# The first expert product as one plain fp32 matmul in place of three products of high and low parts

### Which function is being tuned?

```python
E, K, CAP = 64, 6, 128
scores = softmax(xf @ gate_w.T)
_, idx = top_k(scores + gate_b, K)
weights = take_along_axis(scores, idx, axis=1)
...
xb = zeros((E, CAP, D)).at[se, pos].set(xf[tok], mode='drop')
h = silu(einsum('ecd,eid->eci', xb, w1)) * einsum('ecd,eid->eci', xb, w3)
yb = einsum('eci,edi->ecd', h, w2)
...
y = zeros_like(xf).at[tok].add(contrib * wf[:, None])
z = silu(xf @ ws1.T) * (xf @ ws3.T) @ ws2.T
return (y + z).reshape(shape)
```

### What does the change do?

The gathered rows, evicted from the transpose by ScalarE, go into an fp32 buffer, and the first product is one plain fp32 matmul per half that reads this buffer and the weights as they were loaded. The rounding of the weights on ScalarE, and the two subtractions on VectorE, are gone, with their semaphores. TensorE waits for the eviction and for the weights' load. Before VectorE stores a half of the next slots, it waits itself for the gathers that read the old ones.

```diff
+        xbT = [reg2.cut([P, DC, CAP]) for _ in range(2)]
...
 # TensorE
-                    need(pe, s_xbl, e - 1)
+                    need(pe, s_xbT, e - 1)
...
-                    pe.wait_ge(s_xbl, n + 1)
-                    pe.wait_ge(s_w1l, n + 1)
+                    pe.wait_ge(s_xbT, n + 1)
+                    pe.wait_ge(s_w13[m], 4 * (n - m) + 16)
                     need(pe, s_eh, n - 1)
                     for c in range(DC):
-                        mm = product(ps[:, 2 + m % 2, 0:2 * EI], (xbT_h[m % 2][:, c, :], xbT_l[m % 2][:, c, :]),
-                                     (w13_h[m % 2][:, c, :], w13_l[m][:, c, :]), c == 0, c == 1)
+                        mm = nc.tensor.matmul(ps[:, 2 + m % 2, 0:2 * EI], xbT[m % 2][:, c, :], w13[m][:, c, :],
+                                              start=(c == 0), stop=(c == 1))
 # ScalarE
-                    nc.scalar.activation(xbT_h[k % 2], ps[:, k % 2, 0:2 * P].rearrange("p (c n) -> p c n", c=DC),
+                    nc.scalar.activation(xbT[k % 2], ps[:, k % 2, 0:2 * P].rearrange("p (c n) -> p c n", c=DC),
                                          ACT.Copy).then_inc(s_xbT, 1)
...
-                if not known or 0 <= n + 2 < E:
-                    e, k = n + 2, (m + 2) % 4
-                    act.wait_ge(s_w13[k], 4 * (e - k) + 16)
-                    need(act, s_eh13, e - 1)
-                    nc.scalar.activation(w13_h[k % 2], w13[k], ACT.Copy).then_inc(s_w1h, 1)
 # VectorE
-                if not known or 0 <= n + 1 < E:
-                    e, k = n + 1, (m + 1) % 4
-                    dve.wait_ge(s_w1h, e + 1)
-                    V.tensor_tensor(w13_l[k], w13[k], w13_h[k % 2].bitcast(F32), ALU.subtract).then_inc(s_w1l, 1)
-                    dve.wait_ge(s_xbT, e + 1)
-                    need(dve, s_eh13, e - 1)
-                    V.tensor_tensor(xbT_l[k % 2], ps[:, k % 2, 0:2 * P].rearrange("p (c n) -> p c n", c=DC),
-                                    xbT_h[k % 2].bitcast(F32), ALU.subtract).then_inc(s_xbl, 1)
                 if m8 in (2, 6) and (not known or 0 <= n < E - EB):
+                    for k in (2, 3):
+                        dve.wait_ge(s_got[k], 4 * (n - m) + 16)
                     keep_slots(b + 1, m8 // 4)
```

More of the change, by code:

```diff
@@ L307, in build @@
         gate_l = cuts(at_word(R1 + gate_at, DC * E, "gate_low"), 0, [DC, E])
-        w13_low = at_word(R1 + w13_at, 4 * DC * 2 * EI, "w13_low")
-        w13_l = [cuts(w13_low, k * DC * 2 * EI, [DC, 2 * EI]) for k in range(4)]
-        xbT_h, xbT_l = ([cuts(pairs_low, (2 * u + k) * DC * CAP, [DC, CAP]) for k in range(2)] for u in range(2))
         high = at_word(R2 + high_at, 2 * 3 * DC * P, "high")
@@ L314, in build @@
         gate_h = cuts(high, 2 * DC * SI, [DC, E])
-        w13_h = [cuts(high, k * DC * 2 * EI, [DC, 2 * EI]) for k in range(2)]
         x_rows = nc.dram_tensor("x_rows", (N, XW), F32, kind="Internal").ap()
@@ L416, in build @@
         s_xbT = sem("s_xbT")
-        s_xbl = sem("s_xbl")
-        s_w1h = sem("s_w1h")
-        s_w1l = sem("s_w1l")
         s_eh13 = sem("s_eh13")
```

### What does the profiler show before the change?

The page is one execution under the profiler, slowest core; times in us unless marked ns, Lnnn a source line. Parts: engine busy times, 40 slices in busy tenths (PEclk is TensorE's granted clock), DMA queues, the critical chain, the costliest instruction groups (busy, mean ns, idle before and its releaser), DMA issues.

```text
span 741.3 us, 10517 instructions
## 1 busy us (share of the span) xinstructions
PE 535.8 (72%) x3187; PEld 449.3 (61%) x3191; DVE 493.5 (67%) x1001; ACT 350.6 (47%) x817; POOL 214.5 (29%) x222
## 2 busy tenths in 40 slices
PE   3956805224554448999999989688898899889945
PEld 3734603102332337999999978476776777679934
DVE  2867997999999753544454463555777677767615
ACT  0239611303332335666776642253666566667710
POOL 2010101000000250111111120415677677777720
PEclk9977957555777559999999999889899999999968
DMA  9930000002700000000000000100466665757646
GB/s 295 379 138 0 1 0 0 0 0 62 234 1 0 0 1 23 22 23 23 23 22 1 2 1 1 42 19 23 133 186 197 183 205 165 216 177 213 194 187 242
DMA packets 43978, 67.33 MB, mean 91 GB/s; under 512 B 11084, under 2 KB 27076, under 8 KB 43810
## 3 DMA queue, kind: packets, MB, share of 16 engines
q1 hardware_dynamic: 36770, 64.62, 27.0%
q0 software_dynamic: 7168, 2.20, 1.4%
HBM read 66.81 MB, written 17.72 MB: 114 GB/s over the span
## 4 chain that ended last, share of the span: by engine, by line
PE 37%; DVE 32%; ACT 9%; DMA 9%; issue 9%; POOL 3%; SPq 1%; POOLq 0%; DVEq 0%; ACTq 0%
PE ps L705 5%; DMA y_rows<-region 5%; PE ps L706 5%; PE ps L707 5%; PE ps L846 4%; PE ps L881 4%; ACT region L1237 4%; PE ps L1017 3%; DVE region L1595 3%; DVE region L1524 2%; DMA region<-y_rows 2%; PE ps L717 2%; DVE region L1514 2%; DVE nwt L1355 1%; DVE region L1373 1%
## 5 line engine op out<-in xcount | busy, mean ns | idle before, releaser
L1595 DVE TENSOR_TENSOR region<-ps,region 32x136 f32<-32x136 f32 x128 | 38.1, 297 | 70.3 <-PE ps L846 68.8
L705 PE MATMUL ps<-nTh,high 128*128 128x272 f32 (+2 forms) x248 | 75.6, 305 | 10.1 <-ACT region L1213 4.2
L662 POOL DMA_INDIRECT region<-x_rows,region x64 | 74.3, 1161 | 25.7 <-issue 18.0
L672 POOL DMA_INDIRECT y_rows<-region x64 | 67.5, 1054 | 29.3 <-issue 14.5
L706 PE MATMUL ps<-nTl,high 128*128 128x272 f32 (+2 forms) x248 | 73.8, 297 | 0.0
L582 POOL TENSOR_TENSOR rstd<-veps,mhalf 128x6 f32<-128x6 f32 (+1 forms) x8 | 8.8, 1103 | 222.1 <-DVE veps L1347 222.1
L624 POOL COPY region<-region 32x544 f32<-32x544 f32 x32 | 26.5, 828 | 145.6 <-DVE region L1614 144.2
L1017 PE MATMUL ps<-region 88*128 88x256 f32 x256 | 65.6, 378 | 0.0
L1714 DVE TENSOR_TENSOR w_low<-region,high 128x704 fp32r<-128x704 f32 x64 | 56.8, 887 | 4.2 <-ACT high L1301 2.7
L707 PE MATMUL ps<-nTh,pairs_low 128*128 128x272 f32 x192 | 57.1, 297 | 0.0
L705 PEld LDWEIGHTS ps<-nTh,high 128*128 128x128 f32 (+2 forms) x248 | 48.0, 194 | 12.9 <-ACT region L1213 5.6
(11 more groups left out here) (239 smaller groups left out, 1405.6 us busy)
## 6 DMA issues: line engine op xcount, KB each, us to landing
region<-moe_w SPq DMA_DIRECT2D x64, 352.0 KB
region<-moe_w SPq DMA_DIRECT2D x64, 176.0 KB
y_rows<-zrow SPq DMA_DIRECT2D x1, 6528.0 KB, 24.8
region<-y_rows SPq DMA_DIRECT2D x8, 768.0 KB, 9.8
region<-wqkv SPq DMA_DIRECT2D x8, 384.0 KB, 2.9
region<-patches SPq DMA_DIRECT2D x2, 1152.0 KB, 11.2
region<-ffn_w SPq DMA_DIRECT2D x2, 1024.0 KB, 12.9
region<-ffn_down SPq DMA_DIRECT2D x1, 1024.0 KB, 12.2
```

The source lines that it names most:

```text
L662: nc.gpsimd.indirect_dma_start(out=xb[m8], out_offset=None, in_=x_rows, in_offset=bass.IndirectOffsetOnAxis(ap=sloti[:, m8:m8 + 1], axis=0 ...
L672: nc.gpsimd.indirect_dma_start(out=y_rows, out_offset=bass.IndirectOffsetOnAxis(ap=sld[m8], axis=0), in_=yb[m], in_offset=None, bounds_che ...
L705: nc.tensor.matmul(out, parts_a[0], parts_b[0], start=first, stop=False)
L1595: last = V.tensor_tensor(sc[r, s0:s0 + 8, 0:T].rearrange("p (a b) t -> p a b t", a=4), ps[r, 4:8, 0:4 * GW].rearrange("p a (b h t) -> p a ...
```

### How long did it take before?

| what | value |
|---|---|
| median of 3 runs | 743.76 us (741.42 to 744.24) |
| the profiled execution's own time | 743.06 us |
| its span in the trace | 741.3 us |
| TensorE matmul busy | 535.8 us (72%) |
| VectorE busy | 493.5 us (67%) |
| ScalarE busy | 350.6 us (47%) |
| GpSimd busy | 214.5 us (29%) |

### Faster or slower?

The edit cost 1.0% of the run time.

The changed kernel takes 750.64 us (749.12 to 752.6, 10 runs) against 743.97 us for the kernel before in the same comparison (738.65 to 744.47, 10 runs). The ratio is 1.0102, with a 95% interval of 1.0082 to 1.0121: it is 1% slower. The profiled execution spans 748.8 us, before 741.3.

What follows compares the result with a forecast made beforehand. The prediction took TensorE to bound the expert loop nearly everywhere. First batch about -0.5 us, five middle batches +3 and the last two +3.3 summed to +6 us, giving 749.8 us, range 744.5 to 756.

Steps and rivals of the forecast that it cites:

- That TensorE bounds the loop: Loop over 64 experts: TensorE is the limit nearly everywhere and gains 0.20 us of work an expert, 13 us in all.
- The size of the product: First product on TensorE: four fp32 records of 352 columns, estimated at 1.18 us against 0.98 us before.
- the loss of 1.31 us of VectorE work an expert: Transposes of gated rows, middle experts: they wait less for VectorE without the low parts, relief 1.0 us per eight experts.
- TensorE's wait for the mask of the slot search: Spreading matmul, twice per eight experts: its wait of about 1 us for a VectorE mask stays, the chain not being shortened.
- The middle, five groups of eight experts: Middle of the loop: eight experts go from 24.47 to 25.1 us (+1.64 - 1.0), times five batches +3 us.
- The last experts: Last two batches, no masks and hardly a search: TensorE is full, so 16 x 0.20 = +3.3 us.
- The start of the loop: First batch of eight experts: the search stall and a shorter fill give about -0.5 us.
- the sum of +6 us: Whole kernel: first batch about -0.5, five middle batches +3 and last two batches +3.3 us, summed to +6 us.
- The rival: Middle: less VectorE/GpSimd contention, non-mask stalls vanish, 1.9 us a batch, about 745 us; chances within 0.5% 0.27, faster 0.05.

### Why was the prediction right, and which of its terms were off?

The main cause of the outcome: the first product got longer on the engine that sets the pace. Six matmuls of the reduced type took 0.98 us an expert on TensorE, and the four records of the plain fp32 product take 1.19 us. In the last experts, where TensorE hardly stops, a step went from 2.27 to 2.49 us. With the product exchanged alone, and all rounding and subtracting kept, the kernel took 754.32 us against 744.07; with the VectorE subtractions left out and the three matmuls kept, it took 739.25. The change does both and lands in between, at 750.64 us against 743.97 in its own comparison.

| eight experts of the middle | subtractions kept | left out |
|---|---|---|
| three reduced matmuls | 24.47 us | 23.53 us |
| one plain fp32 product | 26.00 us | 25.27 us |

The distances between the gatings of one such group, read from the timelines of VectorE, show where the two effects sit. The search for the next slots runs on VectorE once in eight steps, between two gatings, and where the subtractions are kept they stand behind it.

| kernel | the step behind the search | the seven other steps |
|---|---|---|
| before | 3.28 us | 21.2 us |
| three reduced matmuls, no subtractions | 2.35 | 21.2 |
| fp32 product, subtractions kept | 3.28 | 22.7 |
| the changed kernel | 2.57 | 22.7 |
| the changed kernel, subtractions that nobody waits for in two steps at the search | 3.28 | 22.6 |
| the same in the six other steps | 2.58 | 22.8 |

The seven other steps follow the product alone: 1.5 us more for plain fp32, 0.22 a step, whatever VectorE has to do. The step behind the search follows VectorE: 3.28 us with the subtractions, and there the longer product costs nothing.

Point by point:

- **That TensorE bounds the loop, and that its added work is paid nearly in full.** Right. Down the columns of the first table the product costs 1.53 and 1.74 us a group; 8 x 0.21 is 1.7. It is 1.53 where the subtractions stay, since one step of eight hides it.
- **The size of the product, worked out from the second product's 0.215 us for a record of 256 columns.** 1.18 us was forecast, and 1.19 came. The Trainium skill, in "FP8 and Floating Point Precision" under "TensorE Precision Notes", says that true fp32 takes four passes through the array. By that rule plain fp32 is four passes a half against three here, an estimated ratio of 1.33. The trace agrees with it in direction, with 1.19 against 0.98 us, a ratio of 1.21 rather than 1.33: the three rounded matmuls start 0.16 us apart, and a plain fp32 matmul takes 0.59 us a half.
- **That the loss of 1.31 us of VectorE work an expert is worth only about 1.0 us for eight experts.** Right in place, slightly high. Leaving the subtractions out gave 0.94 us with the three matmuls, and 0.73 with the fp32 product, where ScalarE's rounding of the weights is gone too. The forecast took 1.0 as the sum of waits of TensorE for the gating, "0.6 us and more" each, once or twice in eight experts; from 560 to 700 us the trace before has five, 2.8 us in all, none above 0.6, which is one in eight experts; the weight loads in front of them waited up to 0.9. That the place is the step behind the search was shown by putting subtractions back that nobody waits for: in two steps at the search they made a group 25.88 us long, in the six others only 25.39, against 25.27 without any. No run left out the rounding of the weights alone; as 25.88 comes without it and 26.00 with it, at most 0.12 us a group is left for it.
- **That TensorE's wait for the mask of the slot search, about 1 us twice in eight experts, stays.** Right: 10 waits of 9.2 us in all, where it was 10.0. It hangs on product, Silu, gating and mask, and lost less than 0.1 us each time.
- **The middle, five groups of eight experts at +0.64 us each, +3 us.** It came to +3.73 us. A group got 0.80 us longer: 1.53 for the product less 0.73 of relief, where 1.64 less 1.0 was forecast. The relief is the term that was put too high. (With 0.20 us an expert the sums are 1.6 for a group and 3.2 for the last sixteen experts, where 1.64 and 3.3 were written; it changes nothing.)
- **The last experts, +3.3 us.** They cost +2.92: one step behind a search is among them, and gave something back.
- **The start of the loop, forecast as a gain of 0.5 us.** This step failed. From the matmuls that spread the codes for the first slots to the last step of the first eight it took 35.59 us against 34.37, a loss of 1.22. The product's cost was not nothing here, the fill got no shorter (the transposes ahead of the first product start 12.62 us into this stretch in both kernels), and the relief was small. The first product ran while the granted clock was 0.50, the level of 1.2 GHz (519 to 523 us before, 520 to 524 after). The clock had fallen while TensorE waited 0.94 us each for two masks and then 1.3 us for the gathered rows. There the four records take 2.35 us against 1.77 for the six, a loss of 0.58 for one expert instead of 0.21. Five more products at the full clock cost about 1.05. Behind the first search TensorE waited 0.78 us for the gating before, and still 0.32 after, a relief of 0.46. The three make 1.17 of the 1.22 us.
- **The end, for which the sum had no term.** It got 1.26 us shorter, and that hid the miss at the start. That the sum of +6 us is so near the measured +6.67 is in part luck: of the 7.5 us between the two profiled executions, 0.89 lies ahead of the loop, in code that the change doesn't touch, and the misses at the start (+1.7) and in the middle (+0.7) stand against the end (-1.3) and the last experts (-0.4).
- **The rival, that VectorE and GpSimd contend less, all waits but the mask's vanish and the time is 745 us or below.** It was not borne out: the relief in a group was 0.73 to 0.94 us and not 1.9. GpSimd's gathers did get shorter (from 1165 to 1026 ns on average from 560 to 700 us), but TensorE has no wait for GpSimd or for gathered rows in this stretch that could be cut. GpSimd waited more itself, 26.1 us for ScalarE before its write-backs where it was 6.1.

### What carries over to other kernels?

Where several reduced matmuls with high and low parts stand against one plain fp32 matmul, compare them on TensorE first: here 0.98 us against 1.19, and the pace is TensorE's. Work taken from VectorE and ScalarE, 115 us of busy time here, is worth only what TensorE waits for, and that sat in one of eight steps, behind a search that filled VectorE. Subtractions that nobody waits for, put into chosen steps, are a cheap way to tell a queue on an engine from contention with it.

### What was not expected?

- **A shorter read-back after the slower loop.** All expert results are read back before the last sums. The wait for this read that ends last, from the end of the issue of its eighth transfer to the landing, took 16.14 us before and 16.38 us with three matmuls and no low parts. With a plain fp32 product it took 14.66 us in the changed kernel and 14.29, 14.46 and 14.62 us in its three variants. The instructions of the read are the same in all six kernels, and each number is one profile. What makes it was not tried, so it stays open. It takes back part of what the product costs. From the first slots to the last expert the changed kernel takes 206.18 us (507.80 to 713.98) and the one with three matmuls and no low parts 192.45 (508.09 to 700.54), 13.7 us less; from there to the end it is 34.82 against 37.96, of which 1.7 us is the read-back and 1.7 us the matmuls of the last token sums. These take 2.87 us at a granted clock of 1.00 in the one, and 4.55 us at 0.61 on average in the other. So the two profiled executions differ by 10.3 us (748.8 against 738.5) and not by the 13.7 of the loop.
- **Contention that costs nothing.** GpSimd's gathers took 1165 ns on average before and 1026 ns without the subtractions, in the stretch from 560 to 700 us, and its write-backs went from 1071 to 1017 ns. The median gather took 1026 ns in both. In the kernel before, 13 gathers between 556 and 704 us took longer, 1.2 to 1.7 us, and each of the 13 began 0.07 to 0.56 us after the start of a subtraction of 704 columns; the 20 that met one but began with it, ahead of it or in its last 0.1 us took 1.03 us. So in these records it goes with which of the two starts first, and not with how much VectorE has to do: with the fp32 product and all subtractions kept the mean was 1052 ns. No run moved the one against the other on purpose. With the subtractions put back in six of eight steps the gathers took 1051 and the write-backs 1089 ns, and still the group of eight experts was only 0.12 us longer.
